# Moving softmax factors, their scales and the denominators' reciprocals in a recurrent layer with attention experts

### What is the reference?

```python
# recurrent layer, one step per token
m_next = max(f_t + m, i_t)
i_s = exp(i_t - m_next);  f_s = exp(f_t + m - m_next)
c = f_s * c + i_s * tz_t
n = f_s * n + i_s
h = o_t * (c / (n + 1e-06))
...
# experts: for every expert, every head
q, k, v = x @ qw.T + qb_, x @ kw.T + kb_, x @ vw.T + vb_
p = softmax(q @ k.T * scale)
o = (p @ v) @ ow.T + ob_
acc = acc + o * gate_of_expert
```

### What does the change do?

GpSimd: at position 4 the scales of the unit before come ahead of the stabilizer, the copy g_cur and the denominators, and no longer behind them. VectorE: at position 4 the factors come ahead of the gates, the masked output and the scans. All four chunks of reciprocals rdn are made at position 6, where before two were made at position 5 and two at position 6. At position 7 the hidden state stands ahead of the scales as it did.

```diff
@@ GpSimd, cycle
+                if q1 is not None and p == 4:
+                    input_times_z(q1)
+                if q1 is not None and p == 7:
+                    hidden(q1)
+                if exists(n - 1):
+                    scaled(n - 1, (p - 1) % PAIRS, 0)
+                    scaled(n - 1, (p - 1) % PAIRS, 1)
                 if p == 4:
 
                     out_done = None if isinstance(b, int) and b == 0 else b
                     if q1 is not None:
-                        input_times_z(q1)
                         stabilized(q1, out_done)
                     else:
                         pool.wait_ge(s["out_ps"], out_done)
                     pool.tensor_copy(g_cur[:, :], g_T[:, :]).then_inc(s["gcur_ready"], 1)
                     if q1 is not None:
                         denominators(q1)
-                if q1 is not None and p == 7:
-                    hidden(q1)
-                if exists(n - 1):
-                    scaled(n - 1, (p - 1) % PAIRS, 0)
-                    scaled(n - 1, (p - 1) % PAIRS, 1)
@@ VectorE, cycle
                 if q1 is not None and p == 4:
                     forget_chunk(q1, 3)
+                if p == 4 and exists(n - 1):
+
+                    factors(n - 1, (p - 1) % PAIRS, b)
                 if q2 is not None and p == 4:
                     gates(q2)
                 if p == 4 and exists(n - 4):
@@ VectorE, cycle
-                if exists(n - 1):
+                if exists(n - 1) and p != 4:
                     factors(n - 1, (p - 1) % PAIRS, b if p >= 1 else b - 1)
                 if q0 is not None and p == 2:
                     moments_in(q0)
-                if q1 is not None and p == 5:
-                    denominator_chunk(q1, 0)
-                    denominator_chunk(q1, 1)
                 if q1 is not None and p == 6:
-                    denominator_chunk(q1, 2)
-                    denominator_chunk(q1, 3)
+
+                    for k in range(4):
+                        denominator_chunk(q1, k)
```

### Where does the old version spend its time?

How to read it: one execution, slowest core, us unless ns; L and a number is a source line. 1 busy time by engine, 2 the same in 40 slices (tenths; PEclk the granted TensorE clock), 3 DMA queues, 4 the chain that set the end, 5 groups by cost and what they waited for, 6 DMA issues and landing times.

```text
span 1011.9 us, 33741 instructions
## 1 busy us (share of the span) xinstructions
PE 953.1 (94%) x12314; PEld 714.5 (71%) x12314; DVE 845.5 (84%) x2157; ACT 825.6 (82%) x2646; POOL 745.4 (74%) x917
## 2 busy tenths in 40 slices
PE   7788999999999999999999999999999999999998
PEld 6556676767767676676767767676676767767776
DVE  6788888888888888888888888888888888886764
ACT  3387979789797978979789797978979789797975
POOL 3158778778778768778778778778777787876765
PEclk9799999999999999999999999999999999999999
DMA  6000000000000000000000000000000000000000
GB/s 206 2 2 2 2 7 1 5 0 0 5 0 5 0 0 5 0 5 0 5 0 0 5 0 5 0 0 5 0 5 0 5 1 2 7 2 7 2 8 6
DMA packets 9503, 7.94 MB, mean 8 GB/s; under 512 B 1896, under 2 KB 8176, under 8 KB 9456
## 3 DMA queue, kind: packets, MB, share of 16 engines
q1 hardware_dynamic: 9024, 7.04, 2.2%
q10 hardware_dynamic: 432, 0.26, 0.1%
HBM read 5.20 MB, written 2.10 MB: 7 GB/s over the span
## 4 chain that ended last, share of the span: by engine, by line
PE 57%; ACT 13%; DVE 12%; POOL 12%; issue 5%; DMA 0%; DVEq 0%; ACTq 0%; POOLq 0%
PE ps_mv L909 18%; PE ps_s L1032 15%; PE ps_mv L1062 14%; PE ps_t L1048 9%; ACT prob L443 8%; POOL prob L289 7%; DVE negmax L723 3%; ACT probT L451 3%; DVE q_m L705 1%; POOL eps_m L260 1%; DVE run_m L576 1%; POOL run_n L266 1%; POOL go_n L271 1%; DVE s_f L566 1%; POOL o_sum L294 1%
## 5 line engine op out<-in xcount | busy, mean ns | idle before, releaser
L289 POOL TENSOR_TENSOR prob<-prob,fac 128x512 f32<-128x512 f32 x512 | 516.7, 1041 | 143.9 <-DVE fac L736 142.5
L443 ACT ACTIVATE prob<-ps_s,negmax 128x256 f32<-128x256 f32 x1024 | 478.0, 487 | 83.6 <-DVE negmax L723 83.4
L723 DVE TENSOR_REDUCE negmax<-ps_s 128x2 f32<-128x512 f32 x512 | 330.0, 682 | 53.3 <-PE ps_s L1032 50.4
L451 ACT ACTIVATE probT<-ps_t 128x1024 f32<-128x1024 f32 x253 | 263.5, 1042 | 58.9 <-PE ps_t L1048 57.6
L1032 PE MATMUL ps_s<-k_m,q_m 64*128 64x256 f32 x2048 | 278.6, 397 | 24.8 <-POOL prob L289 14.8
L1062 PE MATMUL ps_mv<-probT,v_m 128*64 128x256 f32 x2016 | 242.7, 380 | 2.8 <-ACT probT L451 2.7
L1032 PEld LDWEIGHTS ps_s<-k_m,q_m 64*128 64x128 f32 x2048 | 178.4, 188 | 81.8 <-issue 27.0
L443 ACT ACTIVATION_READ_ACCUMULATOR prob<-ps_s,negmax 128x1 f32 x1024 | 225.6, 220 | 0.0
L1062 PEld LDWEIGHTS ps_mv<-probT,v_m 128*64 128x64 f32 x2016 | 145.5, 136 | 77.6 <-ACT probT L451 7.6
L1048 PEld LDWEIGHTS ps_t<-ident,prob 64*128 64x128 f32 x4048 | 154.8, 139 | 47.5 <-issue 42.1
L1048 PE MATMUL ps_t<-ident,prob 64*128 64x64 f32 x4048 | 176.9, 225 | 0.7 <-ACT probT L451 0.7
(11 more groups left out here) (139 smaller groups left out, 868.3 us busy)
## 6 DMA issues: line engine op xcount, KB each, us to landing
out<-xs SPq DMA_DIRECT2D x16, 128.0 KB, 1.8
xs<-in_x SPq DMA_DIRECT2D x1, 640.0 KB, 10.9
q_w<-in_qW SPq DMA_DIRECT2D x1, 512.0 KB, 4.9
k_w<-in_kW SPq DMA_DIRECT2D x1, 512.0 KB, 5.8
v_w<-in_vW SPq DMA_DIRECT2D x1, 512.0 KB, 6.6
v_b<-in_vb SPq DMA_DIRECT2D x1, 512.0 KB, 7.4
o_w<-in_oW SPq DMA_DIRECT2D x1, 512.0 KB, 8.1
w_gates<-in_W ACTq DMA_DIRECT2D x1, 256.0 KB, 3.3
```

What stands on the lines that cost most here:

```text
L289: pool.tensor_tensor(pr, pr, bc(fac[:, u * 4 + 2 * h:u * 4 + 2 * h + 2], T), ALU.mult).then_inc(s["scaled_ready"], 1)
L443: act.activation(prob[u][:, c * T:(c + 1) * T], ps_s[r][:, c * T:(c + 1) * T], ACT.Exp, bias=negmax[:, u * 4 + c:u * 4 + c + 1], accum_out ...
L451: act.activation(dst, src[:, :].rearrange("p (o i q) -> p o i q", o=2, q=64), ACT.Copy).then_inc(s["pT_ready"], 1)
L723: dve.tensor_reduce(negmax[:, u * 4 + 2 * h:u * 4 + 2 * h + 2], ps_s[r][:, h * 512:(h + 1) * 512].rearrange("p (c k) -> p c k", c=2), AX.X ...
```

### What were the times without the change?

| what | value |
|---|---|
| median of 3 runs | 1013.44 us (1013.22 to 1014.22) |
| the profiled execution | 1014.03 us, span 1011.9 us, mean granted clock 0.993 |
| TensorE (PE) busy | 953.1 us, 94% |
| VectorE (DVE) busy | 845.5 us, 84% |
| ScalarE (ACT) busy | 825.6 us, 82% |
| GpSimd (POOL) busy | 745.4 us, 74% |
| chain that ended last | PE 57%, ACT 13%, DVE 12%, POOL 12%, issue 5% |

### What was predicted before the run?

TensorE was taken to set the pace at positions 4 to 6. A gain of 0.95 us less 0.4 us lost gave 0.55 us in each of 14 batches, 7.7 us: 1005.7 us predicted, range 999 to 1013.

### What happened to the run time?

Change in run time: +1.9%.

The changed kernel takes 1032.23 us (1031.84 to 1034.09, 4 runs) against 1013.33 us before, a ratio of 1.0192 (95% interval 1.0174 to 1.0210): 19 us slower, where 1005.7 us was forecast.

A forecast was written before the change was run, and what follows sets the result against it.

The forecast's parts named there:

- idle hole of GpSimd: GpSimd, position 4: four scales of 4.04 us move into a 3.06 us hole before eps_m; no engine waits, no gain.
- The stall at position 6: TensorE waits 1.24 us for VectorE's mask; moving two reciprocals from in front saves 0.95 us, leaving 0.3 us.
- ScalarE's wait for the copy g_cur: Position 5: the copy comes 1.98 us later, ScalarE's g_T loses about 0.65 us; 0.4 us per batch charged.
- The strongest way to a slower kernel: ScalarE's 0.65 us delays keys and transposed copy, TensorE pays fully: 9 us, about 1022.5 us; slower by over 0.2%: 0.12.

### Why was the prediction wrong?

The main cause of the 19 us is that the change runs GpSimd's four scales (4.04 us, position 4) at the same time as VectorE's gate arithmetic. Four VectorE instructions with both inputs in SBUF, 0.16 to 0.2 us each when alone, each end only when the scale at hand ends. The group takes 3.60 us instead of 0.79 us. Behind it in VectorE's list stand the masked output, the scans and the finished output of the batch before, and TensorE waits 1.95 us for the last of these at position 5. With GpSimd's order alone put back, the four took 0.16 to 0.2 us each again and the kernel 1009.9 us; with two of the four made in one instruction it took 1017.1 us instead of 1032.2 us.

- **The step that failed.** The forecast said that the scales move into an idle hole of GpSimd, that no engine waits for them, and that this "gains nothing by itself" and costs only what it delays on GpSimd behind them. It priced the move on GpSimd's own timeline and put the overlap with VectorE at nothing, without a reason: VectorE's gate instructions were to keep their durations. The last of them became more than five times as long (0.17 to 0.96 us). GpSimd was idle in that hole because it waited for VectorE's scan: the change filled the hole beside the very instructions that stand ahead of that scan. The trace before held a warning: x_n, the normed input of a later batch, two VectorE instructions of 0.3 us, took 1.46 us where it ran beside the scales, and 0.59 us in the changed kernel where it did not.
- **What the Trainium skill says of it.** The Trainium skill, "SBUF — State Buffer", section "Who interferes with whom", states that a VectorE instruction with two SBUF inputs contends with a GpSimd instruction that reads SBUF. The same page of the Trainium skill, section "Summary: rules for kernel authors", states that the second one to issue blocks until the first has finished. The trace agrees for VectorE: the products end with one scale each (0.96 to 0.99 us against 1.04 us), while a masked output, one of whose inputs is in PSUM, took its usual 0.69 us beside the scales in the run with GpSimd's order put back, and reciprocals, with one input, keep theirs (1.78 us for four beside the scales). That the cause is a shared port is the Trainium skill's account; the runs here show the waits, not the port.
- **The stall at position 6: right in kind, too large in size.** The forecast read TensorE's 1.24 us there as a wait for VectorE's mask, against the profile, which named GpSimd's prob, and that was right. With the reciprocals alone moved the stall fell from 1.24 to 0.56 us, the profile named the mask, and the kernel took 1006.8 us (ratio 0.9935, 0.9918 to 0.9951). The forecast took 0.95 us off the stall, the recorded time of two reciprocals; it was 0.68 us, as this time overlaps the instructions beside it.
- **In the changed kernel the same gain comes by another way.** The stall at position 6 is gone altogether, and it is gone too, at 1032.0 us, with the reciprocals left where they were. The new order frees GpSimd while x_n runs, so x_n gives back 0.9 us ahead of the mask, and the reciprocals have nothing left to save.
- **ScalarE's wait for the copy g_cur: it did not come.** The forecast let GpSimd's copy come late by as much as the scales end late, and charged 0.4 us per batch for ScalarE, which may not overwrite g_T before. The copy comes later still, as GpSimd stands another 1.31 us after the scales for VectorE's scan. The copy ends at 514.72 us in the batch shown, but g_T starts at 514.92 us right behind ScalarE's work of before, as ScalarE had itself been held up by VectorE's late maxima (2.57 us before its first exponential of that position).
- **The strongest way to a slower kernel** was forecast at 1022.5 us, by that wait of ScalarE passed on to TensorE. The kernel is slower by more than that, and by another way.
- **From 0.77 us per batch to 19 us.** A batch takes 61.25 instead of 60.48 us, which is some 10 us over the run. Most of the rest lies in the first batch, where the same delay of VectorE makes TensorE stand 3.93 us instead of 0.57 us, and in three others. In these four the granted TensorE clock shows its lower level, 1.2 GHz, in stretches of 3 to 9 us after the new stalls (0.51 in one from 78.5 to 87 us). With two of the gate products made in one, and a stall of 1.25 us, the three later stretches are gone. Why some of the equal stalls are followed by the low clock and others not, the runs do not settle.

### What carries over to other kernels?

Before work is moved into an idle hole of GpSimd, look at what VectorE does in that hole. Here instructions with two inputs in SBUF paid up to one whole GpSimd instruction each, although they are tiny, and as GpSimd's hole was a wait for VectorE, they stood ahead of what others wait for. Where the overlap cannot be avoided, fewer and wider instructions paid less here, and products with an input in PSUM and reciprocals paid nothing. A releaser named by the profile can be one that merely ended at the same moment: check by the code which semaphore is waited for.

### What did the runs show of the hardware that was not expected?

- A VectorE product of 128x2 or 128x16 elements, 0.16 to 0.2 us alone, took 0.59 to 0.99 us, and one of 128x32 elements 0.99 us, beside GpSimd products of 128x512 elements (1.04 us each). GpSimd's own four products stayed at 4.03 to 4.04 us: only the small instructions paid.
- x_n, a VectorE instruction with one SBUF tensor and per-partition scalars, pays as well: 1.44 to 1.77 us for two beside the scales, 0.59 us without. The same section of the Trainium skill's "SBUF — State Buffer" counts tensor_scalar among the instructions that can take the ports shared with GpSimd, in VectorE's 2-port modes; the trace agrees that it pays, and no row shows the mode. The reciprocal rdn, also with one input, does not pay: 0.49 to 0.55 us each in every run, with the scales beside it or not.
- Stalls of 1.95 us in TensorE were followed by a granted clock of 0.53 to 0.56 over some 3.5 us in three of the batches, and by about 1.00 in the others.
